# Macaron block on one core: an FFN tile moved ahead of the first down product, GpSimd's norm moved between product and sums, decays moved ahead of the conversions, the norm's copy moved to the end of the convolutions

## The chip, the cores and the metric

One NeuronCore of a Trainium2 chip runs the whole program. The metric is the device time of one execution in microseconds (us); the median over repeated runs counts. A profiled execution gives the trace from which all rows below are taken.

## The reference

The input x has 2 sequences of 512 tokens with 512 features. Three layers run one behind the other, each on a layernorm of x and each added to x: an FFN at half weight, a mamba mixer, the same FFN again at half weight.

```
x = x + 0.5 * ffn(layernorm(x))          # W dequantised from int4 groups, I = 1792
    ffn:  silu(x Wg) * (x Wu) @ Wd
x = x + mamba(layernorm(x))              # D = 1024 channels, N = 16 states, kernel 4, R = 32
    u, gate = x W_in ; u = silu(causal_conv4(u) + b)
    dt, B, C = rmsnorm of the three parts of u Wx ; delta = softplus(dt Wdt + bias)
    state = exp(delta A) * state + (delta u) B ; y = state . C      # step by step over tokens
    out = ((y + u D) * silu(gate)) W_out
x = x + 0.5 * ffn(layernorm(x))
```

## The kernel before

The 1024 tokens are cut into 4 chunks of 256 (chunks 0 and 1 are the first sequence). All weights of the FFN stay in the on-chip memory. Everything on the five engines is written out by hand, in order, with semaphores; each engine runs its own list and waits where it stands in it. The list goes through 16 **stages**, the same on every engine:

```
STAGES = [(1, 0), ("m", 0), (1, 1), ("m", 1), (1, 2), ("g", 0), ("m", 2), (2, 0), ("g", 1), (1, 3), ("m", 3), (2, 1), ("g", 2), (2, 2), ("g", 3), (2, 3)]
```

(1, c) and (2, c) are the FFN of chunk c, ("m", c) is the mamba stage up to the projections for dt, B and C, ("g", c) is the gate and the output projection. The state recurrence of a chunk is spread over the stages behind its mamba stage. Its unit is the **duo**: two channel slices and two states. A duo d is

- on ScalarE two *decays*, exp(delta A), into the PSUM tile dA (`decay(0)`, `decay(1)`, L561), each waiting for a scan of the duo before;
- on GpSimd the *product* (delta u) B (`weigh`, L404), two duos ahead of the sums;
- on VectorE four scans (L837), then the product with C (`times_c`, L850);
- on GpSimd two *sums* (`add_up`, L415 and L422).

There are 128 duos. PLAN says how many run in each stage: a count ahead of the first tile, one per tile, and for mamba stages two more behind. `PLAN["m", 1]` is `(1, [1, 1, 1, 1, 1, 1, 0, 0], [1, 1])`; that of ("m", 2) is the same, and ("m", 3) has 2 in its first two tiles.

An **FFN stage** has 14 tiles of 128 columns, written (it, s) with it = 0 to 6 and s = 0, 1. For each TensorE makes gate and up into the PSUM tile gu[s] (`gate_up`, 24 matmuls, L1112), ScalarE the tanh (L606), VectorE the two multiplications (L914, L923) into hT[s], and TensorE the down product into acc (`down`, 4 matmuls, L1126). Tile 2 of the diff's sense is (1, 0), the third one. In the four FFN stages behind a mamba stage (TAIL) the matmuls for delta (`deltas`, L1232, L1238) stand behind the first two gate_ups. They write into acc, so the first `down` there waits until ScalarE's eight softplus (`finish_mamba`, L757) have read it.

In a **mamba stage** of chunk 1 to 3 TensorE takes eight slices j: the input projection `in` j into acc (L1183), ScalarE's `conv_in` (three copies, L654 to L657), the convolution as matmuls with diagonals `taps` j (L1208), ScalarE's `conv_out` (bias, L675, and tanh, L677), VectorE's `silu` (L992), and two slices later the projection Wx (L1191). ScalarE also writes the start of y (`y_init`, L662) and at the end the squares for the rmsnorm (L699), which wait for the last L1191. TensorE's transposes for the next stage stand behind the last L1191.

The **layernorm** of a stage is VectorE's statistics (L798 to L806), GpSimd's power and shift (`norm_rstd`, L387 and L389), ScalarE's copy into xn (`normed`, L513), TensorE's transposes (L1085), and ScalarE's conversions out of PSUM into xT_f (`transposed`, L531 or L533). Stages in PREPARED get their norm inside the stage before; ("m", 1), ("m", 3) and (2, 3) do not.

Of the kernel before, what the change touches and what calls it, by code (L numbers as in the profile page):

```python
# [37 lines left out]
KH, IT, DT = H // P, I // P, D // P  # L38
# [23 lines left out]
STAGES = [(1, 0), ("m", 0), (1, 1), ("m", 1), (1, 2), ("g", 0), ("m", 2), (2, 0), ("g", 1), (1, 3), ("m", 3), (2, 1), ("g", 2), (2, 2), ("g", 3), (2, 3)]  # L62

NEXT = {("m", 0): (1, 1), ("m", 1): (1, 2), (1, 2): ("g", 0), ("g", 0): ("m", 2), ("m", 2): (2, 0), (2, 0): ("g", 1), ("g", 1): (1, 3), ("m", 3): (2, 1), (2, 1): ("g", 2), (2, 2): ("g", 3)}
PREPARED = list(NEXT.values())
# [30 lines left out]
NORM_AT = DT - 3  # L96
# [26 lines left out]
def behind(stage):  # L123
    return dict(zip(STAGES, STAGES[1:])).get(stage)
# [48 lines left out]
def macaron_kernel(nc, x_in, gq, gs, uq, us, dq, ds_, wstream, convw, convb, wx, lnw, wdt, dtb, a_in, dpar, bc_dram, y_out):  # L173
    with ExitStack() as ctx:
# [200 lines left out]
        @block.gpsimd  # L375
        def _(g):
            nc.gpsimd.memset(ident[:], 1.0).then_inc(id0_s, 1)
            g.wait_ge(id0_s, 1)
            nc.gpsimd.affine_select(out=ident[:], in_=ident[:], compare_op=ALU.is_equal, fill=0.0, base=0,
                                    pattern=[[-1, P]], channel_multiplier=1).then_inc(const_s, 1)  # L380
            nc.gpsimd.memset(neghalf[:], -0.5).then_inc(const_s, 1)
            g.wait_ge(const_s, 2)

            def norm_rstd(stage):
                m = STAGES.index(stage)
                g.wait_ge(var_s, TT * (m + 1))
                nc.gpsimd.tensor_tensor(rstd, var, neghalf[:, 0:TT], ALU.pow).then_inc(rstd_s, 1)  # L387
                g.wait_ge(rstd_s, m + 1)
                nc.gpsimd.tensor_tensor(shift, negmean, rstd, ALU.mult).then_inc(shift_s, 1)  # L389

            weighed, summed, opened = [0], [0], [0]

            def weigh():

                d = weighed[0]
                weighed[0] += 1
                c, p, jj, h = place(d)
                if jj == 0 and h == 0:
                    g.wait_ge(bc_s[p % 2], 32 * ((PASSES * c + p) // 2 + 1))
                if p == 0 and h == 0:  # L400
                    g.wait_ge(du_s, TURNS * c + jj + 1)
                if d >= 2:
                    g.wait_ge(scan_s, 2 * (d - 1))
                nc.gpsimd.tensor_tensor(wbuf[:, 2 * h:2 * h + 2, :, :],  # L404
                                        u2[:, c % 2, 2 * jj:2 * jj + 2, :].unsqueeze(2).to_broadcast([P, 2, QN, T]),
                                        bcr[:, p % 2, 0, QN * h:QN * h + QN, :].unsqueeze(1).to_broadcast([P, 2, QN, T]),
                                        ALU.mult).then_inc(w_s, 1)

            def add_up():

                d = summed[0]
                summed[0] += 1
                c, p, jj, h = place(d)
                g.wait_ge(z_s, d + 1)
                nc.gpsimd.tensor_tensor(zbuf[:, h, 0, :, :], zbuf[:, h, 0, :, :], zbuf[:, h, 1, :, :], ALU.add).then_inc(zz_s, 1)  # L415
                if p == 0 and h == 0:
                    g.wait_ge(yi_s, DT * c + 2 * jj + 2)
                g.wait_ge(zz_s, d + 1)
                if d:
                    g.wait_ge(sum_s, d)  # L420
                yj = y2[:, c % 2, 2 * jj:2 * jj + 2, :]
                nc.gpsimd.tensor_tensor(yj, yj, zbuf[:, h, 0, :, :], ALU.add).then_inc(sum_s, 1)  # L422

            def weigh_up_to(d):

                while weighed[0] < min(d, PER_CHUNK * opened[0]):
                    weigh()

            def duos(n):

                for _ in range(n):
                    weigh_up_to(summed[0] + 3)
                    add_up()

            def delta_u(c, jj):


                g.wait_ge(mx_s, DT * c + 2 * jj + 2)
                g.wait_ge(yi_s, DT * c + 2 * jj + 2)
                u = u2[:, c % 2, 2 * jj:2 * jj + 2, :]  # L440
                nc.gpsimd.tensor_tensor(u, u, delta2[:, c % 2, 2 * jj:2 * jj + 2, :], ALU.mult).then_inc(du_s, 1)

            def ffn(layer, c, nxt):
                stage = layer, c
                before, tiles = PLAN[stage]
                if stage not in PREPARED:
                    norm_rstd(stage)
                if stage == STAGES[0]:
                    up_low(0, 0)
                    up_low(1, 1)  # L450
                    for i in range(2, IT // 2):
                        up_low(i, 0)
                if OPENS.get(stage) == "head":
                    opened[0] += 1
                    delta_u(TAIL[stage], 0)
                    weigh_up_to(summed[0] + 2)
                    for jj in range(1, TURNS):
                        delta_u(TAIL[stage], jj)
                duos(before)
                for n in range(IT):  # L460
                    duos(tiles[n])
                    if n == 0 and nxt:
                        norm_rstd(nxt)
                    if OPENS.get(stage) == "tiles" and n < TURNS:
                        delta_u(TAIL[stage], n)
                    if OPENS.get(stage) == "tiles" and n == TURNS - 1:
                        opened[0] += 1
                        weigh_up_to(summed[0] + 2)

            def up_low(i, b):  # L470
                g.wait_ge(prep_hi[1], i + 1)
                nc.gpsimd.tensor_tensor(wu[:, 1, :, bass.ds(i * 256, 256)], stg_w[b][:, 1, :].rearrange("p (k o) -> p k o", k=KH),
                                        wu[:, 0, :, bass.ds(i * 256, 256)], ALU.subtract).then_inc(prep_lo[1], 1)

            def mamba(c, nxt):
                before, tiles, behind = PLAN["m", c]
                if ("m", c) not in PREPARED:
                    norm_rstd(("m", c))
                duos(before)
                for j in range(DT):  # L480
                    duos(tiles[j])
                    if j == NORM_AT:
                        norm_rstd(nxt)
                g.wait_ge(ms_s, 3 * (c + 1))
                if c:
                    g.wait_ge(sn_s, 3 * TT * c)
                nc.gpsimd.tensor_tensor(rms[:], ms[:], neghalf[:, :].rearrange("p (a b) -> p a b", a=3), ALU.pow).then_inc(rms_s, 1)
                for n in behind:
                    duos(n)

            def out(c, nxt):
                before, tiles = PLAN["g", c]
                if ("g", c) not in PREPARED:
                    norm_rstd(("g", c))
                duos(before)
                for n in range(DT):
                    duos(tiles[n])
                    if n == 0 and nxt:
                        norm_rstd(nxt)

            schedule(ffn, mamba, out)


        @block.scalar
        def _(act):
# [62 lines left out]
            def duos(n):  # L568

                for _ in range(n):  # L570
                    decay(0)
                    decay(1)
# [69 lines left out]

            def mamba(c, nxt):
                before, tiles, behind = PLAN["m", c]
                duos(min(before, 1))
                if ("m", c) not in PREPARED:
                    normed(("m", c))
                duos(max(before - 1, 0))
                transposed(("m", c))
                act.wait_ge(hz_s, c // PER_BATCH + 1)  # L650

                def lin_out(j, xs, lin):
# [11 lines left out]
                if by_pe(c):  # L664
# [16 lines left out]
                    if c >= 2:  # L681
                        act.wait_ge(used_s, base("g", c - 2) + 2 * DT)
                    for j in range(DT + 1):
                        if j < DT and tiles[j]:
                            decay(0)
                        if j < DT:
                            conv_in(j)
                        if j < DT and tiles[j]:
                            decay(1)
                        if j == NORM_AT + 2:  # L690
                            normed(nxt)
                        if j:
                            conv_out(j - 1)
                        if j < DT and tiles[j]:
                            duos(tiles[j] - 1)
                        if j >= 3:
                            y_init(j - 3)
                    act.wait_ge(wx_s, c + 1)
# [371 lines left out]
        def _(pe):  # L1070
# [25 lines left out]
            def ffn(layer, c, nxt):  # L1096
# [35 lines left out]
                last = IT // 2 - 1  # L1132
# [19 lines left out]
                        down(last - 1, s, 2 * last + 1)  # L1152
                    down(last, 0, 2 * last + 2)
                else:
                    down(0, 0, None)
                    for it in range(1, last):
                        gate_up(it, 0, None)
                        down(it - 1, 1, None)
                        gate_up(it, 1, None)
                        down(it, 0, None)  # L1160
# [140 lines left out]
```

## Time and profile before

| what | value |
|---|---|
| median of 3 runs (lowest, highest) | 1009.65 us (1006.08, 1012.43) |
| the profiled execution | 1010.13 us |
| its span, first to last instruction | 1008.4 us |
| mean granted TensorE clock | 0.912 of 2.4 GHz |
| busy: TensorE, VectorE, GpSimd, ScalarE | 82%, 72%, 67%, 42% |

The span and the execution's own time differ by 1.7 us, the work around the first and last instruction. The first 146 us unpack the weights and run chunk 0 up to its first product; duos run from there to about 892 us; the rest is FFN and output projection alone. Busy shares over the whole span say little here, since the stages have different limits.

### The profile page before, as it was taken

What the parts mean: (1) busy time and instruction counts of PE and PEld (TensorE: products, weight loads), DVE (VectorE), ACT (ScalarE), POOL (GpSimd) and SP (SyncE); (2) the same over time, 40 slices, a digit from 0 to 9 for tenths busy, and PEclk for the clock granted to TensorE, in tenths of its full rate; (3) what the DMA queues carried; (4) which work ended last, traced back from release to release, by engine and by line L of the source; (5) the groups of instructions that cost most, each with busy time, mean ns of one, the idle gap of its engine ahead of it and who ended that gap; (6) DMA issues with size and microseconds to landing.
All of it is one profiled execution on the core that took longest, in us unless ns stands there. A gap on an engine that the chain in (4) does not pass through costs nothing. (4 is left out here: it accounts for less than half of the span.)

```text
span 1008.4 us, 12715 instructions
## 1 busy us (share of the span) xinstructions
PE 828.9 (82%) x4296; PEld 574.3 (57%) x4296; DVE 723.4 (72%) x1298; ACT 424.5 (42%) x1018; POOL 675.5 (67%) x450
## 2 busy tenths in 40 slices
PE   3897779959699778859976799686899768999798
PEld 2665656637566445746644466475566446666565
DVE  5862629968569989777989699785499987962222
ACT  5421654336564435564443344364544434421100
POOL 3220029978679999958999699795599996940000
PEclk9998889969799989978999899777799888999799
DMA  9984220105110225410114201032101240004000
GB/s 310 330 277 170 82 85 1 43 11 167 34 39 4 61 80 163 115 44 1 42 69 130 69 26 43 26 88 55 59 26 43 84 147 1 1 7 141 1 1 21
DMA packets 45378, 78.02 MB, mean 77 GB/s; under 512 B 4449, under 2 KB 19041, under 8 KB 45313
## 3 DMA queue, kind: packets, MB, share of 16 engines
q1 hardware_dynamic: 40704, 60.43, 19.6%
q10 hardware_dynamic: 4608, 16.78, 4.9%
q8 instruction: 34, 0.56, 0.2%
q14 instruction: 32, 0.25, 0.1%
HBM read 72.87 MB, written 4.33 MB: 77 GB/s over the span
## 5 line engine op out<-in xcount | busy, mean ns | idle before, releaser
L404 POOL TENSOR_TENSOR scanbuf<-u,scanbuf 128x1024 f32<-128x1024 f32 x128 | 301.6, 2357 | 67.2 <-DVE st L837 46.4
L561 ACT ACTIVATE dA<-delta,a_sb 128x256 f32<-128x256 f32 x512 | 222.1, 469 | 228.7 <-DVE st L837 225.4
L1126 PE MATMUL acc<-wd,hT_f 128*128 128x512 f32 x448 | 222.3, 624 | 26.2 <-issue 13.1
L1112 PE MATMUL gu<-xT_f,wg 128*128 128x256 f16 x1344 | 179.8, 288 | 34.3 <-DVE xT_f L814 21.2
L1112 PEld LDWEIGHTS gu<-xT_f,wg 128*128 128x128 f16 x1344 | 137.2, 103 | 112.7 <-issue 69.1
L837 DVE TENSOR_TENSOR_SCAN st<-dA,carry,scanbuf 128x256 f32<-128x256 f32 x256 | 177.2, 742 | 28.4 <-POOL scanbuf L404 14.0
L837 DVE TENSOR_TENSOR_SCAN st<-dA,scanbuf 128x256 f32<-128x256 f32 x256 | 161.2, 682 | 48.7 <-ACT dA L561 25.5
L415 POOL TENSOR_TENSOR scanbuf<-scanbuf 128x512 f32<-128x512 f32 x128 | 162.5, 1270 | 18.5 <-DVE scanbuf L850 18.5
L1112 PE MATMUL gu<-xT_f,wu 128*128 128x256 f16 x1344 | 172.7, 280 | 0.0
L422 POOL TENSOR_TENSOR y<-y,scanbuf 128x512 f32<-128x512 f32 x128 | 162.3, 1268 | 10.9
L850 DVE TENSOR_TENSOR scanbuf<-st,scanbuf 128x1024 f32<-128x1024 f32 x128 | 156.7, 1224 | 5.1
L1112 PEld LDWEIGHTS gu<-xT_f,wu 128*128 128x128 f16 x1344 | 135.7, 101 | 19.6
L1126 PEld LDWEIGHTS acc<-wd,hT_f 128*128 128x128 f32 x448 | 79.3, 195 | 102.6 <-issue 74.0
L606 ACT ACTIVATE tbuf<-gu 128x256 f32<-128x256 f32 x112 | 41.6, 371 | 157.8 <-PE gu L1112 157.8
L914 DVE SCALAR_TENSOR_TENSOR tbuf<-tbuf,gu 128x256 f32<-128x256 f32 x112 | 45.9, 410 | 78.8 <-ACT tbuf L606 78.8
L1250 PE MATMUL gu<-xT_f,stream 128*128 128x256 f32 x256 | 68.1, 420 | 27.3 <-DVE y L1054 25.2
L1183 PE MATMUL acc<-xT_f,stream 128*128 128x256 f32 x256 | 71.7, 433 | 16.2 <-ACT hist L657 13.2
L1250 PEld LDWEIGHTS gu<-xT_f,stream 128*128 128x128 f32 x256 | 52.5, 211 | 46.4 <-issue 34.5
L1183 PEld LDWEIGHTS acc<-xT_f,stream 128*128 128x128 f32 x256 | 52.8, 215 | 29.9 <-ACT hist L657 18.0
L387 POOL TENSOR_TENSOR ln<-ln,neghalf 128x2 f32<-128x2 f32 x16 | 11.4, 712 | 85.6 <-DVE ln L806 85.6
L1085 PE MATMUL gu<-ident,xn 128*128 128x128 f32 x128 | 26.1, 372 | 50.4 <-ACT xn L513 40.8
L923 DVE SCALAR_TENSOR_TENSOR hT_f<-tbuf,gu 128x256 f32<-128x256 f32 x112 | 47.1, 421 | 16.7 <-PE acc L1126 13.0
(83 smaller groups left out, 665.9 us busy)
## 6 DMA issues: line engine op xcount, KB each, us to landing
stream<-in_wstream SPq DMA_DIRECT2D x96, 256.0 KB, 2.7
scanbuf<-bc_scratch ACTq DMA_DIRECT2D x32, 512.0 KB, 4.8
stream<-diag_scratch SPq DMA_DIRECT2D x24, 256.0 KB, 2.6
scanbuf<-in_gate_q SPq DMA_DIRECT2D x6, 512.0 KB, 5.6
scanbuf<-in_gate_s SPq DMA_DIRECT2D x6, 512.0 KB, 6.7
scanbuf<-in_up_q SPq DMA_DIRECT2D x6, 512.0 KB, 7.2
scanbuf<-in_up_s SPq DMA_DIRECT2D x6, 512.0 KB, 8.2
y<-in_down_q SPq DMA_DIRECT2D x12, 256.0 KB, 4.1
```

The costliest lines, as they stand in the source:

```text
L404: nc.gpsimd.tensor_tensor(wbuf[:, 2 * h:2 * h + 2, :, :], u2[:, c % 2, 2 * jj:2 * jj + 2, :].unsqueeze(2).to_broadcast([P, 2, QN, T]), bcr ...
L415: nc.gpsimd.tensor_tensor(zbuf[:, h, 0, :, :], zbuf[:, h, 0, :, :], zbuf[:, h, 1, :, :], ALU.add).then_inc(zz_s, 1)
L422: nc.gpsimd.tensor_tensor(yj, yj, zbuf[:, h, 0, :, :], ALU.add).then_inc(sum_s, 1)
L561: ins = nc.scalar.activation(dA[s][:, i, :], delta2[:, c % 2, 2 * jj + s, :], ACT.Exp, scale=a_sb[:, p, 2 * jj + s, QN * h + i:QN * h + i ...
L837: ins = nc.vector.tensor_tensor_scan(st[:, s, i, :], dA[s][:, i, :], wbuf[:, 2 * h + s, i, :], init, ALU.mult, ALU.add)
L850: nc.vector.tensor_tensor(zbuf[:, h, :, :, :].rearrange("p n s t -> p s n t"), st[:, :, :, :], bcr[:, p % 2, 1, QN * h:QN * h + QN, :].uns ...
L914: nc.vector.scalar_tensor_tensor(tbuf[:, s, :], tbuf[:, s, :], 1.0, gu[s][:, 0, :], ALU.add, ALU.mult).then_inc(a_s, 1)
L923: nc.vector.scalar_tensor_tensor(hT[:, s, :], tbuf[:, s, :], 0.5 * SH / (SX * SW) ** 2, gu[s][:, 1, :], ALU.mult, ALU.mult).then_inc(h_s, 1)
L1112: ins = nc.tensor.matmul(gu[s][:, which, :], w[:, a, k, bass.ds(it * 256 + s * P, P)], xT16[:, b, k, :], start=(k == 0 and a == b), stop=( ...
L1126: ins = nc.tensor.matmul(acc[tt][:, :], hT[:, s, tt * P:(tt + 1) * P], tile(wd, it * 2 + s), start=starts, stop=ends)
L1183: ins = nc.tensor.matmul(out_, w[:, k * P:(k + 1) * P], xT[:, k, :], start=(k == 0), stop=(k == KH - 1))
L1250: ins = nc.tensor.matmul(gu[j % 2][:, 0, :], w[:, k * P:(k + 1) * P], xT[:, k, :], start=(k == 0), stop=(k == KH - 1))
```

## The change

Four moves in the hand-written order; no instruction is added or removed.

1. TensorE, FFN stages behind a mamba stage: gate_up of tile (1, 0) comes ahead of the first down product.
2. GpSimd: a norm that falls to a tile with a duo goes between that duo's product and its sums; a norm that stood at the head of the next stage goes into the last duo of the stage before.
3. ScalarE, head of a mamba stage whose tile 0 has a duo: `decay(0)` comes ahead of the two conversions and `decay(1)` right behind them; both stood around `conv_in(0)`.
4. ScalarE, end of a mamba stage of chunks 1 to 3: the norm's copy comes behind the last `conv_out` and no longer ahead of `conv_out(6)`.

```diff
-            def duos(n):
+            def duos(n, norm=None):
-                for _ in range(n):
+                for i in range(n):
                     weigh_up_to(summed[0] + 3)
+                    if norm and i == n - 1:
+                        norm_rstd(norm)
                     add_up()
+                if norm and not n:
+                    norm_rstd(norm)
...
+                late = behind(stage) if behind(stage) not in PREPARED else None
                 for n in range(IT):
-                    duos(tiles[n])
-                    if n == 0 and nxt:
-                        norm_rstd(nxt)
+                    duos(tiles[n], {0: nxt, IT - 1: late}.get(n))
...
                 for j in range(DT):
-                    duos(tiles[j])
-                    if j == NORM_AT:
-                        norm_rstd(nxt)
+                    duos(tiles[j], nxt if j == NORM_AT else None)
...
                     normed(("m", c))
-                duos(max(before - 1, 0))
+                if tiles[0]:
+                    decay(0)
                 transposed(("m", c))
+                if tiles[0]:
+                    decay(1)
...
                     for j in range(DT + 1):
-                        if j < DT and tiles[j]:
+                        if 0 < j < DT and tiles[j]:
                             decay(0)
                         if j < DT:
                             conv_in(j)
-                        if j < DT and tiles[j]:
+                        if 0 < j < DT and tiles[j]:
                             decay(1)
-                        if j == NORM_AT + 2:
-                            normed(nxt)
                         if j:
                             conv_out(j - 1)
                         if j < DT and tiles[j]:
                             duos(tiles[j] - 1)
+                        if j == DT:
+                            normed(nxt)
...
-                    down(0, 0, None)
-                    for it in range(1, last):
+                    if (layer, c) not in TAIL:
+                        down(0, 0, None)
+                    gate_up(1, 0, None)
+                    if (layer, c) in TAIL:
+                        down(0, 0, None)
+                    down(0, 1, None)
+                    gate_up(1, 1, None)
+                    down(1, 0, None)
+                    for it in range(2, last):
```

On TensorE, in the FFN stage (1, 2) behind mamba stage 1, the order from the second gate and up on is before (ssmT is the input of the delta matmuls, wd the down weights):

```order
L1112 MATMUL gu1<-xT_f,wu 128x256 x12
L1238 MATMUL acc1<-ssmT,wdt_sb 128x256 x2
L1238 MATMUL acc0<-ssmT,wdt_sb 128x256 x2
L1126 MATMUL acc0<-wd,hT_f 128x512
L1126 MATMUL acc1<-wd,hT_f 128x512
L1112 MATMUL gu0<-xT_f,wg 128x256 x12
L1112 MATMUL gu0<-xT_f,wu 128x256 x12
```

and after the change:

```order
L1111 MATMUL gu1<-xT_f,wu 128x256 x12
L1245 MATMUL acc1<-ssmT,wdt_sb 128x256 x2
L1245 MATMUL acc0<-ssmT,wdt_sb 128x256 x2
L1111 MATMUL gu0<-xT_f,wg 128x256 x12
L1111 MATMUL gu0<-xT_f,wu 128x256 x12
L1125 MATMUL acc0<-wd,hT_f 128x512
L1125 MATMUL acc1<-wd,hT_f 128x512
```

The 24 matmuls of tile (1, 0) into gu0 now stand between the delta matmuls and the first down product.

On ScalarE, at the head of mamba stage 2, the order is before (the first two rows are the last duo ahead of the stage's tiles):

```order
L561 ACTIVATE dA1<-delta2,a_sb 128x256 x2
L548 DMA scanbuf<-bc_scratch 128x1024 x2
L533 ACTIVATE xT_f<-gu0 128x4x128
L533 ACTIVATE xT_f<-gu1 128x4x128
L561 ACTIVATE dA0<-delta2,a_sb 128x256 x2
L654 ACTIVATE ur<-hist 128x3
L656 ACTIVATE ur<-acc0 128x256
L657 ACTIVATE hist<-acc0 128x3
L561 ACTIVATE dA1<-delta2,a_sb 128x256 x2
```

and after the change:

```order
L557 ACTIVATE dA1<-delta2,a_sb 128x256 x2
L544 DMA scanbuf<-bc_scratch 128x1024 x2
L557 ACTIVATE dA0<-delta2,a_sb 128x256 x2
L529 ACTIVATE xT_f<-gu0 128x4x128
L529 ACTIVATE xT_f<-gu1 128x4x128
L557 ACTIVATE dA1<-delta2,a_sb 128x256 x2
L653 ACTIVATE ur<-hist 128x3
L655 ACTIVATE ur<-acc0 128x256
L656 ACTIVATE hist<-acc0 128x3
```

The decay into dA0 moved ahead of the conversions into xT_f, and the one into dA1 ahead of the three copies of conv_in.

On ScalarE, at the end of mamba stage 2, from conv_in(7) on, before:

```order
L657 ACTIVATE hist<-acc0 128x3
L513 ACTIVATE xn<-x,ln 128x512 x2
L675 ACTIVATE gu0<-gu0,convb_sb 128x256
L677 ACTIVATE u2<-gu0 128x256
L662 ACTIVATE y2<-u2,dh_sb 128x256
L675 ACTIVATE gu1<-gu1,convb_sb 128x256
L677 ACTIVATE u2<-gu1 128x256
L662 ACTIVATE y2<-u2,dh_sb 128x256
L699 ACTIVATE tbuf<-acc1 128x128
```

and after the change:

```order
L656 ACTIVATE hist<-acc0 128x3
L674 ACTIVATE gu0<-gu0,convb_sb 128x256
L676 ACTIVATE u2<-gu0 128x256
L661 ACTIVATE y2<-u2,dh_sb 128x256
L674 ACTIVATE gu1<-gu1,convb_sb 128x256
L676 ACTIVATE u2<-gu1 128x256
L509 ACTIVATE xn<-x,ln 128x512 x2
L661 ACTIVATE y2<-u2,dh_sb 128x256
L698 ACTIVATE tbuf<-acc1 128x128
```

The norm's copy into xn moved behind both exits of the convolution. GpSimd's norm in the same place moved from behind the sums of the last duo to ahead of them.

## Rows read from the trace of the kernel before

**Rows 1.** Stretches: busy per engine (instructions), granted clock, DMA share, GB/s.

```profile
146.00:887.00 741.00, 610.67 (x3105) 421.27 (x3103) 609.52 (x1081) 344.80 (x838) 641.61 (x420) 0.90 0.19 58
887.00:1008.40 121.40, 110.51 (x597) 74.68 (x596) 36.27 (x78) 15.29 (x36) 8.68 (x9) 0.95 0.12 35
389.80:391.80 2.00, 1.99 (x8) 1.44 (x8) 2.00 (x4) 0.87 (x2) 1.26 (x1) 1.00 0.84 321
656.70:660.30 3.60, 3.59 (x9) 2.88 (x10) 3.00 (x6) 1.89 (x6) 3.60 (x3) 0.50 0.00 0
```

**Rows 2.** Costliest groups: GpSimd's three instructions of a duo; busy us, mean ns, idle ahead.

```profile
L404 POOL TENSOR_TENSOR scanbuf<-u,scanbuf 128x1024 f32<-128x1024 f32 x128 | 301.6, 2357 | 67.2 <-DVE st L837 46.4
...
L415 POOL TENSOR_TENSOR scanbuf<-scanbuf 128x512 f32<-128x512 f32 x128 | 162.5, 1270 | 18.5 <-DVE scanbuf L850 18.5
L422 POOL TENSOR_TENSOR y<-y,scanbuf 128x512 f32<-128x512 f32 x128 | 162.3, 1268 | 10.9
```

**Rows 3.** Timeline, end of mamba stage 1: start, us, engine, [idle ahead and releaser].

```profile
253.95 1.95 PE L1208 MATMUL gu<-ur,stream 128*128 128x256 f32 x8
...
256.20 0.71 POOL L387 TENSOR_TENSOR ln<-ln,neghalf 128x2 f32<-128x2 f32 x1
...
259.83 0.44 ACT L675 ACTIVATE gu<-gu,convb_sb 128x256 f32<-128x256 f32 x1
260.30 0.38 ACT L677 ACTIVATE u<-gu 128x256 f32<-128x256 f32 x1
260.58 0.50 ACT L662 ACTIVATE y<-u,dh_sb 128x256 f32<-128x256 f32 x1
262.35 0.28 ACT L699 ACTIVATE tbuf<-acc 128x128 f32<-128x128 f32 x1 [1.26 <-PE acc L1191]
```

**Rows 4.** Timeline, ends of mamba stages 2 and 3.

```profile
423.53 1.95 PE L1208 MATMUL gu<-ur,stream 128*128 128x256 f32 x8
...
432.57 0.28 ACT L699 ACTIVATE tbuf<-acc 128x128 f32<-128x128 f32 x1 [1.26 <-PE acc L1191]
...
687.51 1.95 PE L1208 MATMUL gu<-ur,stream 128*128 128x256 f32 x8
...
692.63 1.52 ACT L513 ACTIVATE xn<-x,ln 128x512 f32<-128x512 f32 x2 [6.34 <-POOL ln L389]
...
697.69 0.28 ACT L699 ACTIVATE tbuf<-acc 128x128 f32<-128x128 f32 x1 [1.26 <-PE acc L1191]
```

**Rows 5.** Timeline, heads of mamba stages 1 and 3.

```profile
210.12 0.14 DVE L806 TENSOR_SCALAR ln<-mv 128x1 f32<-128x1 f32 x1
...
214.29 1.52 ACT L513 ACTIVATE xn<-x,ln 128x512 f32<-128x512 f32 x2 [7.55 <-POOL ln L389]
...
640.45 0.14 DVE L806 TENSOR_SCALAR ln<-mv 128x1 f32<-128x1 f32 x1
...
642.35 1.52 ACT L513 ACTIVATE xn<-x,ln 128x512 f32<-128x512 f32 x2 [5.27 <-POOL ln L389]
...
649.57 0.20 ACT L654 ACTIVATE ur<-hist 128x3 f32<-128x3 f32 x1 [2.93 <-PE acc L1183]
...
658.23 0.42 DVE L992 SCALAR_TENSOR_TENSOR u<-u,gu 128x256 f32<-128x256 f32 x1 [0.60 <-ACT u L677]
```

**Rows 6.** Timeline, head of mamba stage 2, ScalarE.

```profile
388.67 1.08 ACT L533 ACTIVATE xT_f<-gu 128x512 f32<-128x512 f32 x2 [1.70 <-PE gu L1085]
390.90 0.87 ACT L561 ACTIVATE dA<-delta,a_sb 128x256 f32<-128x256 f32 x2 [1.14 <-DVE st L837]
```

**Rows 7.** Timeline, FFN stages behind mamba stages 1, 2 and 3.

```profile
283.12 2.89 PE L1126 MATMUL acc<-wd,hT_f 128*128 128x512 f32 x4 [2.46 <-issue]
...
289.83 0.42 DVE L914 SCALAR_TENSOR_TENSOR tbuf<-tbuf,gu 128x256 f32<-128x256 f32 x1 [3.79 <-ACT tbuf L606]
...
466.48 2.36 POOL L404 TENSOR_TENSOR scanbuf<-u,scanbuf 128x1024 f32<-128x1024 f32 x1 [3.59 <-DVE st L837]
...
722.89 4.65 POOL L404 TENSOR_TENSOR scanbuf<-u,scanbuf 128x1024 f32<-128x1024 f32 x2 [10.17 <-DMA scanbuf<-bc_scratch]
```

More of the change, by code:

```diff
@@ L445, in ffn @@
                 before, tiles = PLAN[stage]
-                if stage not in PREPARED:
+                if stage == STAGES[0]:
                     norm_rstd(stage)
-                if stage == STAGES[0]:
                     up_low(0, 0)
@@ L476, in mamba @@
                 before, tiles, behind = PLAN["m", c]
-                if ("m", c) not in PREPARED:
-                    norm_rstd(("m", c))
                 duos(before)
                 for j in range(DT):
-                    duos(tiles[j])
-                    if j == NORM_AT:
-                        norm_rstd(nxt)
+                    duos(tiles[j], nxt if j == NORM_AT else None)
                 g.wait_ge(ms_s, 3 * (c + 1))
@@ L492, in out @@
                 before, tiles = PLAN["g", c]
-                if ("g", c) not in PREPARED:
-                    norm_rstd(("g", c))
+                late = behind(("g", c)) if behind(("g", c)) not in PREPARED else None
                 duos(before)
                 for n in range(DT):
-                    duos(tiles[n])
-                    if n == 0 and nxt:
-                        norm_rstd(nxt)
+                    duos(tiles[n], {0: nxt, DT - 1: late}.get(n))
             schedule(ffn, mamba, out)
@@ L644, in mamba @@
                 before, tiles, behind = PLAN["m", c]
-                duos(min(before, 1))
+                duos(before)
                 if ("m", c) not in PREPARED:
                     normed(("m", c))
-                duos(max(before - 1, 0))
+                if tiles[0]:
+                    decay(0)
                 transposed(("m", c))
+                if tiles[0]:
+                    decay(1)
                 act.wait_ge(hz_s, c // PER_BATCH + 1)
```

## The prediction

> **What bounds the kernel now.** I read the table of stretches first, for where each engine is busy. While duos run, from 146 to 887 us, GpSimd is busy 641.6 of 741 us and VectorE 609.5; behind that TensorE is busy 110.5 of 121.4 us [rows 1]. So the end is TensorE's alone, and it starts when the recurrence is through. Then the costliest groups: a duo costs GpSimd 2.36 + 1.27 + 1.27 = 4.90 us [rows 2], and 128 of them 627 us. GpSimd has about 99 us of holes in that stretch, and the time of the kernel is its work and these holes. No hole lies inside the long runs of tiles; they are at the stage boundaries, where it waits for VectorE, and VectorE there for ScalarE or TensorE. What shortens such a boundary shifts everything behind it, as long as GpSimd's own list has a hole there. The timelines of the boundaries therefore carry the sum; all four moves act there and nowhere else.
>
> **Ends of the mamba stages 1 to 3 (copy last, norm ahead of the sums).** In stage 1 GpSimd's norm starts at 256.20, and ScalarE has stood for it ahead of conv_out(6). The two conv_outs come only then, the second at 259.83, although the last taps ended at 253.95 + 1.95 = 255.90; the square for the rmsnorm follows at 262.35 [rows 3]. After the change conv_out(7) starts at 255.9 and takes 0.44 + 0.38 and a gap, 0.85 together; the norm then no longer stands in front, and its own start moves by the two sums, 2.54 us [rows 2], to 253.7, ahead of that. The copy takes 1.52 [rows 5], one y_init 0.50, so the square stands at 255.90 + 0.85 + 1.52 + 0.50 = 258.77: **3.58 us** earlier. VectorE's silu(7) and TensorE's last projection lie beside the copy. The same counting in stage 2 gives 425.48 + 2.87 = 428.35 against 432.57, **4.22 us**, and in stage 3 689.46 + 2.87 = 692.33 against 697.69, **5.36 us** [rows 4]; there the copy could not have started before 692.63 - 2.54 = 690.09, just ahead of the end of conv_out(7) at 690.31. Behind the square every step follows in a chain (decays, conversions, rmsnorm, gate and up), and GpSimd has no duo to do, so this goes through whole. Sum 13.2. Bounds: if the norm's place alone counted, 2.5 each, 7.6 together; above, the idle time of TensorE there could also let it stay at its upper clock level, which I price at nothing.
>
> **First gate and up ahead of down (stages (1, 2) and (2, 0)).** Behind mamba stage 1 TensorE stands 2.46 us for ScalarE's softplus before the first down; the gate and up of tile (1, 0) come after it, and VectorE then stands 3.79 us for their tanh at 289.83 [rows 7]. With the 24 matmuls in front the tanh is ready while VectorE is still in the scan ahead, so the whole 3.79 goes. The second multiplication still needs hT[0] free, that is the down product; this one starts when the softplus ends, as before, and is through before VectorE comes to it. Behind mamba stage 2 the same wait shows at GpSimd, 3.59 us at 466.48 [rows 7]; I take that, since GpSimd is the one with the fuller list. Behind mamba stage 3 the first product waits 10.17 us for the load of B and C [rows 7], and behind stage 0 it is the same; there TensorE's order sets nothing, and I take 0. Sum 7.4; bounds 3.6 (one of the two shows) and 7.6.
>
> **Heads of the mamba stages 1 and 3 (unprepared norms).** In stage 1 ScalarE stands 7.55 us for the norm, whose variances are there at 210.26; the two sums move behind it, so the copy at 214.29 starts **2.54 us** earlier [rows 2, 5]. The decay pulled ahead of the conversions runs while TensorE transposes. In stage 3 the variances come at 640.59, later than the product; the norm can follow them, with 1.07 us to the copy as before, so the copy comes at about 641.6, 0.7 us earlier than 642.35. What more there is comes from the decays: both of tile 0 no longer stand behind conv_in(0) at 649.57, and the tile has a second duo. From 648.8 on I count for ScalarE four decays at 0.87 [rows 6] (3.5), two sets of three copies at an estimated 0.6, a wait of an estimated 0.5 for a scan and one conv_out of 0.85, which puts the first silu at about 654.9 against 658.23 [rows 5]: **3.4 us**. Bounds for stage 3: 0.7 (the norm alone) and 4.1.
>
> **Head of mamba stage 2 (a loss).** Here the norm is prepared, so the conversions start at 388.67 as soon as the transposes are there. The decay that now stands in front of them waits for VectorE's scan of the duo ahead and starts at 390.90 [rows 6]; VectorE comes to that scan late, since it first adds the output projection into x. So the conversions move to 390.90 + 0.87 = 391.77, **3.10 us** later, and TensorE's first input projection with them. TensorE has nothing to do in these 3.1 us, between its transposes and the projection. At granted clock 1.00 (2.4 GHz) the 8 matmuls of such a projection take 1.99 us; behind an idle gap in stage 3, at 0.50 (1.2 GHz), 3.60 [rows 1]. I take one group at the lower level, 1.6 more: 4.7 us lost. Bounds 3.1 (none) and 6.3 (two groups).
>
> The Trainium skill (TensorE: Matmul & The Clock Gate, Why this matters for your kernels) warns against idle gaps between bursts of matmuls because the clock then drops to half. By that rule the gap costs the lower level, as I took it; without it the sum would be 1.6 better. The row at 656.7 agrees with the rule, its granted clock being 0.50; the rule speaks against putting the decay in front.
>
> **The sum.** 13.2 + 7.4 + 2.5 + 3.4 - 4.7 = 21.8 us. All other moved norms stand in tiles without a duo, so nothing changes; in (2, 2) GpSimd's norm may stand a little for the variances, which I price at 0, since it waits for VectorE right behind anyway. Against the profiled execution of 1010.13 (span 1008.4 and 1.7 around it; 0.05% above the median 1009.65) this gives 988.3, so **988 us**. With the good ends (7.6 for the tails, 4.1 and -3.1 for the heads) the gain is 24.3, and with about 3 more, an estimate, for a clock that stays up at the three ends it is 27, which gives 983; with the bad ends (3.6, 0.7 and -6.3) and the ends of the mamba stages whole it is 13.7, which gives 996. The measurement of this kernel can tell about 1%, 10 us, from no change: three runs spread over 6.
>
> **Rivals.**
> 1. Only the ends count. GpSimd's 4.90 per duo takes over at once: behind mamba stages 1 and 2 VectorE is ahead by more than it lags, and what it gains there GpSimd does not take up. Then tails and heads give nothing, the loss in stage 2 stays: 13.2 - 4.7 = 8.5, **1001.6 us**, within 1%. Against it: the 3.59 us are a hole in GpSimd's own list [rows 7]. Chance 0.11.
> 2. The hold in stage 2 is hidden, because the stage ends on something else (GpSimd's late sums): the full 26.5, **983.6 us**. For it: GpSimd lags VectorE in the mamba stages. Against it: in rows 4 the end hangs on conv_out, not on GpSimd, once the norm is moved. Chance 0.12, inside the range.
> 3. Slower: TensorE does not get its clock back. In stage 2 the gap starts a phase at 1.2 GHz in which each slice's `in` and `taps` take 3.6 instead of 2.0 and leave the gaps that keep it there; a slice then takes 7.2 us and some 1.3 of waits (an estimate), 8.5 instead of the 4.9 of its duo [rows 2], 3.6 more for each of 7 slices, 25 us. It decides from about 6 slices on; with it in stage 2 alone the time is about 1013, with stage 3 as well **1038 us**. For it: the stretch at 656.7 with 0.50. Against it: the mean of the whole duo stretch is 0.90 [rows 1], so such phases end. Chance 0.04 for over 1% slower.
>
> **How the numbers follow.** The forecast has 0.73 (with its own range 983 to 996), rival 1 0.11, rival 2 0.12, rival 3 0.04. Faster by over 1% are the forecast and rival 2, 0.85; within 1% rival 1, 0.11; slower 0.04. The range from 982 to 999 leaves out rival 1, rival 3 and a little beyond the bounds at either end.
>
> **What would show it.** In the changed trace ScalarE's copy at the ends of the mamba stages stands behind the last conv_out with next to no wait for GpSimd, and the square comes about 4.8 us after the start of the last taps, where it is 8.4, 9.0 and 10.2 in rows 3 and 4; the first tanh of tile (1, 0) in (1, 2) and (2, 0) keeps VectorE waiting under 0.5 us and GpSimd's holes there (3.59, and its like in (1, 2)) are gone; in mamba stage 2 the conversions wait for a decay, and the first `in` group runs at 0.50. The prediction is wrong if a new wait of more than 2 us shows at VectorE in a tail (the down product late), if the conversions in stages 1 or 3 wait for a decay too, or if GpSimd's holes merely move to the next boundary.

## The result and the profile after

The changed kernel takes 985.69 us (median of four runs, 981.73 to 988.81) beside 1009.36 for the kernel before on the same chip: ratio 0.9753, 95% interval 0.9727 to 0.9779, faster. Timed again in a later comparison it took 988.22 beside 1011.65, ratio 0.9768 (0.9741 to 0.9795). The two differences are 23.7 and 23.4 us; 21.8 were predicted. The profiled execution is the quickest of the first four, 981.73 with a span of 980.0, so it shows 28.4 against the profiled execution of before.

The table of stretches of the changed kernel, the duo stretch and what lies behind it, answers to [rows 1]:

```profile
146.00:858.60 712.60, 595.85 (x3094) 411.75 (x3094) 609.97 (x1081) 344.21 (x839) 641.31 (x420) 0.92 0.19 59
858.60:980.00 121.40, 110.56 (x596) 74.74 (x596) 36.13 (x78) 15.27 (x36) 8.60 (x9) 0.95 0.12 35
```

With the cut at the same distance from the end, the stretch behind the duos is what it was (121.4 us, TensorE busy 110.56), and all 28.4 us come out of the duo stretch: 741 became 712.6, with GpSimd as busy as before (641.31, was 641.61). What went is holes. GpSimd's groups of the changed kernel show which, beside [rows 2] (the last row is the power of the rmsnorm, which GpSimd runs once behind each mamba stage):

```profile
L404 POOL TENSOR_TENSOR scanbuf<-u,scanbuf 128x1024 f32<-128x1024 f32 x128 | 301.8, 2358 | 49.2 <-DVE st L836 29.5 <-DMA scanbuf<-bc_scratch 19.7
L415 POOL TENSOR_TENSOR scanbuf<-scanbuf 128x512 f32<-128x512 f32 x128 | 162.6, 1270 | 17.5 <-DVE scanbuf L849 17.5
...
L486 POOL TENSOR_TENSOR rms<-ms,neghalf 128x6 f32<-128x6 f32 x4 | 5.3, 1330 | 14.0 <-DVE ms L1021 14.0
```

The product's wait for VectorE's scan fell from 46.4 to 29.5 us; one product takes what it took (2358 ns, was 2357). The other 19.7 us are waits for the load of B and C, 20.7 before; no move of the change is aimed at them. The wait for the mean squares ahead of the power fell too, from 27.8 to 14.0 us: these are the ends of the mamba stages.

**Ends of the mamba stages.** The timeline of the end of stage 1 in the changed kernel (start, us, engine, line, operation; in brackets the idle time ahead and its releaser), beside [rows 3]:

```profile
248.91 0.71 POOL L387 TENSOR_TENSOR ln<-ln,neghalf 128x2 f32<-128x2 f32 x1 [0.26 <-DVE ln L805]
248.94 1.95 PE L1215 MATMUL gu<-ur,stream 128*128 128x256 f32 x8
...
250.93 0.45 ACT L674 ACTIVATE gu<-gu,convb_sb 128x256 f32<-128x256 f32 x1 [0.91 <-PE gu L1215]
...
251.69 1.51 ACT L509 ACTIVATE xn<-x,ln 128x512 f32<-128x512 f32 x2
...
253.50 0.26 ACT L698 ACTIVATE tbuf<-acc 128x128 f32<-128x128 f32 x1
```

The copy stands behind the last conv_out and waits for nobody; the square comes 4.56 us after the start of the last taps, where it was 8.40. Stages 2 and 3 show 4.56 and 4.55 (were 9.04 and 10.18).

**Head of stage 2.** ScalarE in the changed kernel, beside [rows 6]: the conversions now stand behind a decay that waits 3.84 us for a scan.

```profile
377.15 0.87 ACT L557 ACTIVATE dA<-delta,a_sb 128x256 f32<-128x256 f32 x2 [3.84 <-DVE st L836]
377.96 1.06 ACT L529 ACTIVATE xT_f<-gu 128x512 f32<-128x512 f32 x2
```

**Tails.** Behind stage 1 the two down products now run after the gate and up of tile (1, 0), and VectorE's first multiplication of that tile no longer waits (in [rows 7] it waited 3.79 us):

```profile
270.77 1.48 PE L1111 MATMUL gu<-xT_f,wg 128*128 128x256 f16 x12
...
273.40 3.60 PE L1125 MATMUL acc<-wd,hT_f 128*128 128x512 f32 x8
...
275.32 0.36 ACT L602 ACTIVATE tbuf<-gu 128x256 f32<-128x256 f32 x1
276.12 0.41 DVE L913 SCALAR_TENSOR_TENSOR tbuf<-tbuf,gu 128x256 f32<-128x256 f32 x1
```

### The profile page after: what moved, and what is told of

It reads as the page before. It is cut to its first block and busy times, and to the rows that moved or that the text cites. A ratio compares the mean times of both kernels' runs of the same rounds, so it can differ in the third digit from the quotient of the medians.

```text
span 980.0 us, 12715 instructions
## 1 busy us (share of the span) xinstructions
PE 812.9 (83%) x4296; PEld 564.6 (58%) x4296; DVE 723.7 (74%) x1298; ACT 423.9 (43%) x1018; POOL 674.0 (69%) x450
## 5 line engine op out<-in xcount | busy, mean ns | idle before, releaser
L404 POOL TENSOR_TENSOR scanbuf<-u,scanbuf 128x1024 f32<-128x1024 f32 x128 | 301.8, 2358 | 49.2 <-DVE st L836 29.5
L1125 PE MATMUL acc<-wd,hT_f 128*128 128x512 f32 x448 | 222.2, 625 | 24.2 <-DVE hT_f L922 20.7
L1111 PE MATMUL gu<-xT_f,wg 128*128 128x256 f16 x1344 | 175.6, 283 | 38.3 <-DVE xT_f L813 25.0
L1111 PEld LDWEIGHTS gu<-xT_f,wg 128*128 128x128 f16 x1344 | 134.6, 101 | 111.7 <-issue 67.2
L836 DVE TENSOR_TENSOR_SCAN st<-dA,carry,scanbuf 128x256 f32<-128x256 f32 x256 | 177.3, 743 | 26.6 <-POOL scanbuf L404 12.9
L1257 PE MATMUL gu<-xT_f,stream 128*128 128x256 f32 x256 | 65.9, 410 | 25.7 <-DVE y L1053 25.5
```

Of the source, the lines that this page charges most:

```text
L404: nc.gpsimd.tensor_tensor(wbuf[:, 2 * h:2 * h + 2, :, :], u2[:, c % 2, 2 * jj:2 * jj + 2, :].unsqueeze(2).to_broadcast([P, 2, QN, T]), bcr ...
L836: ins = nc.vector.tensor_tensor_scan(st[:, s, i, :], dA[s][:, i, :], wbuf[:, 2 * h + s, i, :], init, ALU.mult, ALU.add)
L1111: ins = nc.tensor.matmul(gu[s][:, which, :], w[:, a, k, bass.ds(it * 256 + s * P, P)], xT16[:, b, k, :], start=(k == 0 and a == b), stop=( ...
L1125: ins = nc.tensor.matmul(acc[tt][:, :], hT[:, s, tt * P:(tt + 1) * P], tile(wd, it * 2 + s), start=starts, stop=ends)
L1257: ins = nc.tensor.matmul(gu[j % 2][:, 0, :], w[:, k * P:(k + 1) * P], xT[:, k, :], start=(k == 0), stop=(k == KH - 1))
```

## The experiments

Times are medians; each is compared with runs of the kernel before on its own chip (1009 to 1012). "Head" below is the time from the start of the last x update to the first silu, "end" the time from the start of the last taps to the square, both read from the timelines.

**The two halves of the end, alone and together.** First the copy alone:

```diff
-                        if j == NORM_AT + 2:
-                            normed(nxt)
                         if j:
                             conv_out(j - 1)
...
+                        if j == DT:
+                            normed(nxt)
```

> The kernel before, with the norm's copy of a mamba stage behind the last conv_out alone; GpSimd's norm stays behind the two sums. Worked out from the trace of before: the copy starts when GpSimd's norm is through (257.28, 427.50, 692.63), then 1.52 for the copy and 0.50 for a y_init, so the square comes 3.05, 3.05 and 3.04 us earlier: 9.1 in all, about 1000.5. Rival (the copy in front was not what held the conv_outs; the norm's place on GpSimd is the whole gain): 0 to 2, about 1008.

Measured: 998.32 us, ratio 0.9882 (0.9853 to 0.9910), 12.9 less where 9.1 were expected: the ends give 10.2, and 2.0 come in (2, 1), of which below. In stage 3 of this kernel ScalarE's copy now waits for GpSimd's norm and for nothing else:

```profile
687.34 1.52 ACT L513 ACTIVATE xn<-x,ln 128x512 f32<-128x512 f32 x2 [1.92 <-POOL ln L389]
688.76 0.49 ACT L662 ACTIVATE y<-u,dh_sb 128x256 f32<-128x256 f32 x1
689.16 0.25 ACT L699 ACTIVATE tbuf<-acc 128x128 f32<-128x128 f32 x1
```

Then GpSimd's norms alone (the hunks of the diff in GpSimd's program, nothing else):

> The kernel before, with GpSimd's norms moved alone (between the product and the sums); ScalarE's copy stays ahead of the two conv_outs, the decays and TensorE's order stay. My theory: the copy comes by the two sums, 2.54 us, earlier at each of the three ends, and the conv_outs with it, as the taps end 2.8 to 4.8 us before them: 7.6; the head of stage 1 gives 2.5 more (with its second input group at the full clock 4.2), stage 3's head 0.7: 10.8 to 12.5, about 998. Rival (the norm has to wait for VectorE's variances in the new place, so half is lost): 5, about 1004. Copy and norm overlap: one alone gives 9.1, the other 7.6 at the ends, both together 13.2, not 16.7.

Measured: 997.42, ratio 0.9875 (0.9843 to 0.9907), 13.8 less where 10.8 to 12.5 were expected; the rival, half of it lost, is out. And both together, without the decays and TensorE's move:

> The kernel before, with GpSimd's norm move and the copy last together, without the decays in front and without TensorE's move. Worked out: ends 13.2 (not 9.8 + 9.6, since copy and norm overlap), the head of stage 1 2.7 to 4.2, stage 3's head 0.4 to 0.7: 16.5 to 18, and some 2 to 3 for groups behind the three ends that now run at 2.4 GHz: about 990 to 993. Rival (the two add up, 12.9 + 13.8 by their medians): about 983.

Measured: 989.55, ratio 0.9785 (0.9755 to 0.9814). The parts in the timelines (us; head and end of stages 1 / 2 / 3):

| kernel | head | end |
|---|---|---|
| before | 21.74 / 9.74 / 20.82 | 8.40 / 9.04 / 10.18 |
| copy last alone | 21.81 / 9.74 / 20.73 | 5.14 / 5.74 / 6.58 |
| norms alone | 17.28 / 9.73 / 20.39 | 5.65 / 5.95 / 7.63 |
| both | 17.46 / 9.74 / 20.41 | 4.56 / 4.56 / 4.55 |
| decays alone | 20.14 / 16.26 / 18.10 | 8.38 / 8.11 / 9.25 |
| changed kernel | 17.53 / 13.48 / 17.73 | 4.56 / 4.56 / 4.55 |
| changed kernel, second profile | 17.52 / 15.78 / 17.71 | 4.55 / 4.56 / 4.56 |

Copy and norm overlap, as expected: at the three ends the copy alone gives 10.2 us, the norms alone 8.4, both 13.95. The rival by which they add up is out: by their medians the both-kernel would take about 983 (985 beside its own runs of the kernel before) and takes 989.55. The norms alone also give all that the changed kernel gains at the head of stage 1.

**The decays in front, alone.**

```diff
-                duos(min(before, 1))
+                duos(before)
                 if ("m", c) not in PREPARED:
                     normed(("m", c))
-                duos(max(before - 1, 0))
+                if tiles[0]:
+                    decay(0)
                 transposed(("m", c))
+                if tiles[0]:
+                    decay(1)
```

(and `0 < j` instead of `j` in the conditions of the two decays in the loop)

> The kernel before, with the decays of tile 0 in front of the conversions alone, in all three mamba stages. My theory: stage 1 nothing (its decay runs while TensorE transposes, but the norm's copy is as late as before), stage 2 loses 3.7 to 4.7 as in the changed kernel, stage 3 gains about 2.7 (its two sets of decays no longer stand behind the first tile): a net loss of 1 to 2 us, about 1011 to 1012 beside 1010. Rival (the decays are a gain wherever they stand, the lost time in stage 2 is hidden by GpSimd): 2.7 gained, about 1007.

Measured: 1013.86, ratio 1.0020 (0.9998 to 1.0042): no gain by themselves, and the rival (2.7 gained) is out. The table has the parts: 1.6 and 2.7 gained at the heads of stages 1 and 3, 6.5 lost at the head of stage 2. For stage 1 nothing was expected; the 1.6 are taken up below.

**Is the hold in stage 2 paid for?** The changed kernel with the old order in stage 2:

```diff
-                if tiles[0]:
+                lead = int(("m", c) not in PREPARED)
+                if lead and tiles[0]:
                     decay(0)
                 transposed(("m", c))
-                if tiles[0]:
+                if lead and tiles[0]:
                     decay(1)
...
-                        if 0 < j < DT and tiles[j]:
+                        if lead <= j < DT and tiles[j]:
```

> The changed kernel, except that in mamba stage 2, whose norm is prepared, tile 0's decays stand where they stood before: decay(0) behind the conversions, decay(1) behind conv_in(0). My theory (the hold is real and goes through): the conversions no longer wait for a decay there, the first silu of stage 2 comes 9.7 us after the start of the last x update instead of 13.5, and everything behind is about 3.7 us earlier: about 982.0 by medians, ratio to the kernel before near 0.973. Rival (the hold is hidden, since the stage ends on GpSimd's sums or GpSimd takes up the time anyway): the first silu comes earlier, but GpSimd's sums at the end of stage 2 stand where they did, and the time stays at 985.7.

And the changed kernel once more:

> The changed kernel once more, unchanged, beside the version with the old order in mamba stage 2, so that both stand against the same runs of the kernel before. If the hold in stage 2 goes through: about 0.976 of the kernel before, 3 to 4 us above that version (982.8). If the hold is hidden: the same as that version within 1 us, 0.972. In its trace the first input group of stage 2 again runs at 1.2 GHz behind the wait for the decay (about 3.4 us).

Measured: 982.81 without the hold, ratio 0.9720 (0.9692 to 0.9749), and 988.22 with it, 0.9768 (0.9741 to 0.9795). The intervals still touch, so the times alone only lean to the hold being paid for. The timelines settle it: without the hold the head of stage 2 is 9.74 again, and from the last x update to the square at the stage's end it takes 39.91 us, beside 43.67 and 45.95 in the two profiles of the changed kernel. What the head loses, 3.7 and 6.0, is still missing at the end of the stage. The second profile of the changed kernel loses more there than the first. TensorE's timeline of that profile, the first two input groups of stage 2:

```profile
382.95 3.78 PE L1190 MATMUL acc<-xT_f,stream 128*128 128x256 f32 x8 [3.74 <-ACT xT_f L529]
387.59 3.78 PE L1190 MATMUL acc<-xT_f,stream 128*128 128x256 f32 x8 [0.85 <-ACT hist L656]
```

Its granted clock inside the two groups is 0.50, that is 1.2 GHz. In the first profile of the changed kernel the first of them took 3.40 us, at 0.59, and the second 1.99, at 1.00. The hold is the same in both (3.84 and 3.85 us of wait); what differs by 2.3 us, 13.48 against 15.78, is the clock.

**What of the loss is the clock?** The changed kernel with TensorE's gap filled by transposes of the identity, whose result nobody reads:

```diff
+            def fill(n):
+
+                for i in range(n):
+                    nc.tensor.transpose(acc[0][:, 0:P], ident[:], ident[:])
+
...
                 transposes(("m", c))
-                pe.wait_ge(xhi_s, TT * (STAGES.index(("m", c)) + 1))
                 acc_last = [s for s in STAGES[:STAGES.index(("m", c))] if s[0] != "m"]
                 pe.wait_ge(x_s, updates(*acc_last[-1]))
+                if c and ("m", c) in PREPARED:
+                    fill(20)
+                pe.wait_ge(xhi_s, TT * (STAGES.index(("m", c)) + 1))
```

> The changed kernel, with 20 extra transposes of the identity (their result is not used) on TensorE in the head of mamba stage 2, between the x update and the wait for the conversions that the decay holds up. My theory: of the loss in this stage (2.8 to 5.1 us in two profiles of the changed kernel) 3.0 are the wait for the decay and the rest is the first one or two input groups at 1.2 GHz, because TensorE stood idle ahead of them; with the gap filled both groups take 1.99 us and the loss is 3.0, the time 1 to 2 us under the changed kernel (about 985 to 987). Rival (the level has nothing to do with the gap): the groups stay at 3.4 to 3.8 us and the time is that of the changed kernel or, with the filler in the way, 1 us more.

Measured: 984.07, ratio 0.9726 (0.9704 to 0.9748), 1.6 and 4.2 under the two medians of the changed kernel; the intervals overlap, so the timeline has to decide. TensorE's there:

```profile
375.23 1.04 PE L1084 MATMUL gu<-ident,xn 128*128 128x128 f32 x8
376.77 2.41 PE L1090 MATMUL acc<-ident 128*128 128x128 f32 x20 [0.51 <-DVE x L898]
380.00 1.99 PE L1197 MATMUL acc<-xT_f,stream 128*128 128x256 f32 x8 [0.82 <-ACT xT_f L529]
382.85 1.99 PE L1197 MATMUL acc<-xT_f,stream 128*128 128x256 f32 x8 [0.85 <-ACT hist L656]
```

The granted clock is 1.00 in the filler and in both groups, the hold as long as ever (3.85), and the head 12.08. So the hold itself costs 12.08 - 9.74 = 2.3 us, and the clock behind the gap of 3.7 us another 1.4 or 3.7, one group or two. The Trainium skill (TensorE: Matmul & The Clock Gate, Why this matters for your kernels) advises against idle gaps between bursts of matmuls because the clock drops to half; this pair of runs agrees (0.50 in both groups behind the gap of 3.74 us in the second profile of the changed kernel, 1.00 in both behind the filler).

**TensorE's move alone.** The kernel before with the last hunk of the diff:

> The kernel before, with TensorE's move alone (gate and up of tile (1, 0) in front of the first down behind a mamba stage). My theory: 3.79 us in (1, 2) and 3.59 us in (2, 0), nothing in (1, 1) and (2, 1), where GpSimd waits for the load of B and C; 7.4 in all, about 1002. Rival one (VectorE is ahead of GpSimd, one of the two shows): 3.6, about 1006. Rival two (the tails give back nothing, GpSimd's duos take over): 0, about 1009.

Measured: 1004.28, ratio 0.9932 (0.9909 to 0.9954), 7.0 less. GpSimd's duos behind stages 1 and 2 come 3.92 and 3.65 us earlier across the two tails, 3.79 and 3.59 were expected, and the two other tails give nothing. Both rivals are out. In (1, 2) of this kernel:

```profile
282.70 3.60 PE L1126 MATMUL acc<-wd,hT_f 128*128 128x512 f32 x8
...
284.62 0.36 ACT L606 ACTIVATE tbuf<-gu 128x256 f32<-128x256 f32 x1
...
285.42 0.41 DVE L914 SCALAR_TENSOR_TENSOR tbuf<-tbuf,gu 128x256 f32<-128x256 f32 x1
```

**A version that beats both.** The rows of the changed kernel left one large wait, 10.51 us in (1, 1) and 9.16 in (2, 1), for the load of B and C:

```profile
145.25 4.65 POOL L404 TENSOR_TENSOR scanbuf<-u,scanbuf 128x1024 f32<-128x1024 f32 x2 [10.51 <-DMA scanbuf<-bc_scratch]
```

```profile
695.49 2.34 POOL L404 TENSOR_TENSOR scanbuf<-u,scanbuf 128x1024 f32<-128x1024 f32 x1 [9.16 <-DMA scanbuf<-bc_scratch]
```

The load is issued only behind the second set of four softplus; on top of the old order in stage 2 it was put behind the first:

```diff
-                if half:
+                if not half:
                     stored[0] += 1
                     load_bc()
```

> The version with the old order in mamba stage 2, with one more edit outside the change: the load of B and C is issued behind the first four softplus (half 0) instead of the last four (half 1). In (1, 1) and (2, 1) GpSimd's first product waits for that load, issued at 138.74 and 690.38 in the changed kernel and landed at 145.25 and 695.49; behind the first four softplus (134.17 and 685.76) it would be issued 4.6 us earlier in each. My theory (the load alone ends those waits): 9 us less, about 974. Rival (the decays, the first product of delta and u or the store of B and C are just behind it): 0 to 4, about 979 to 983.

Measured: 968.31 (967.65 to 969.04), ratio 0.9575 (0.9554 to 0.9596): 14.5 less than 982.81, more than the 9 expected. GpSimd's first products of (1, 1) and (2, 1) in this version:

```profile
143.03 4.66 POOL L404 TENSOR_TENSOR scanbuf<-u,scanbuf 128x1024 f32<-128x1024 f32 x2 [5.02 <-DMA scanbuf<-bc_scratch]
```

```profile
684.11 2.35 POOL L404 TENSOR_TENSOR scanbuf<-u,scanbuf 128x1024 f32<-128x1024 f32 x1 [3.93 <-DMA scanbuf<-bc_scratch]
```

The wait is 5.5 and 5.2 us shorter, 10.7 together. Most of the rest, 3.9 us by GpSimd's duos, lies between the heads of stages 1 and 3, at places where the profile without this edit has groups at 1.2 GHz and this one has them at 2.4 (the last gate group ahead of stage 2 took 3.41 us there and 1.96 here); I did not tie those to the edit.

**More filling.** On that version, the gaps ahead of the gate and up behind stages 1 to 3 (28 transposes of the identity) and in the heads of stages 1 and 3 (16) were filled:

> The version with the old order in stage 2 and the early load of B and C (968.3), with extra transposes of the identity on TensorE (their result is not used): 28 ahead of the gate and up behind mamba stages 1 to 3, where TensorE stands some 5 us for the conversions, and 16 ahead of the transposes of mamba stages 1 and 3. My theory: gate and up of tile (0, 0) then take 1.48 + 1.47 us instead of 2.7 + 2.0 to 2.8 behind each of the three stages (1.7 to 2.6 each, on the path to the deltas), and the first input group of stages 1 and 3 1.99 instead of 3.5 to 3.7 (1.5 each): 6 to 10 us less, 958 to 962. Rival (the filler itself runs at 1.2 GHz, 0.24 us each, and stands in the way): 0 to 6 us more, 968 to 974.

> The same with the extra transposes ahead of the gate and up behind mamba stages 1 to 3 alone, not in the heads. My theory: 5 to 7 us less than 968.3, 961 to 963. Rival (the filler runs at 1.2 GHz and delays the gate and up by up to 2 us in each of three places): 968 to 974.

Measured: 967.20 (ratio 0.9549, 0.9524 to 0.9574) and 969.91 (0.9588, 0.9571 to 0.9605) beside 968.31: no difference that can be told. The filler itself ran at 2.4 GHz behind all three stages in both profiles (28 transposes in 3.22 us, granted clock 1.00), against the rival. The gate and up behind it did so behind two stages of three: the granted clock was 1.00 there, but 0.61 behind stage 2 in the profile with all gaps filled and 0.62 behind stage 1 in that with the tails alone filled. Behind stage 1 with all gaps filled (the first group took 2.74 in the version without filling):

```profile
252.29 3.22 PE L1091 MATMUL acc<-ident 128*128 128x128 f32 x28
257.51 1.48 PE L1119 MATMUL gu<-xT_f,wg 128*128 128x256 f16 x12 [2.00 <-DVE xT_f L814]
258.83 1.36 PE L1119 MATMUL gu<-xT_f,wu 128*128 128x256 f16 x11
```

In the heads the 16 transposes did not do it: the first input group of stages 1 and 3 took 3.59 and 3.61 us, where 1.99 was expected. So neither theory holds as written. Where the groups were raised the time came back: with all gaps filled 1.6 us behind stage 1 and 2.7 behind stage 3, counted in GpSimd's duos. But other groups lost it: in the profile with the tails alone filled, both input groups of stage 1's head took 3.78 us (one took 3.47, the other 1.99 without), 2.7 us later; and in either of them GpSimd's duos gave back 2 us at the start of (2, 2), behind gate groups that took 5.38 us for 16 matmuls where 4.04 were taken without filling. Why these groups lose the clock in one profile and keep it in another stays open.

## Why the prediction was right, and where it was off

The frame holds: GpSimd's holes at the boundaries set the time, and what shortens a boundary goes through to the end. The kernel lost 23.4 to 23.7 us by medians, 21.8 were forecast. That the two are so near is in part luck: three terms were off by 0.8 to 1.7, and the clock moved other places by 1 us and more, up and down. By the terms (us gained; measured in the two profiles of the changed kernel):

| term | predicted | measured |
|---|---|---|
| ends of stages 1 / 2 / 3 | 3.58 / 4.22 / 5.36 | 3.84 / 4.48 / 5.63 |
| tails (1, 2) / (2, 0) | 3.79 / 3.59 | 3.91 and 3.53 / 3.62 and 3.61 |
| head of stage 1 | 2.54 | 4.21 and 4.22 |
| head of stage 2 | -4.7 | -3.74 and -6.04 |
| head of stage 3 | 3.4 | 3.09 and 3.11 |
| sum | 21.8 | 25.0 and 22.4 |

Of the 3.4 that the first profile has beyond its sum, 0.8 lie ahead of the first duo and 0.9 in (2, 1); the rest is spread over the stages between. In the second profile the spans differ by 22.3, nearly its sum, but only because what the table leaves out cancels: by GpSimd's duos 1.4 are lost ahead of the first duo and 1.4 behind stage 2, and 0.9 to 1.1 gained in (2, 1) and at the starts of (1, 3) and (2, 2) each.

**Ends.** Right in mechanism and size; the square stands 4.56 behind the start of the taps where 4.82 was worked out. That the norm had to move with the copy is shown by the copy alone, 3.6 instead of 5.63 in stage 3.

**Tails.** Right for the wait that the move is about: VectorE's wait for the tanh of tile (1, 0) went from 3.79 us to nothing in (1, 2) and from 4.92 to 0.64 in (2, 0), GpSimd's holes there went with it, and rival 1 (only the ends count) falls. In (2, 0) another wait grew. Before, the up of tile (0, 0) behind stage 2 took 1.56 us:

```profile
440.83 1.56 PE L1112 MATMUL gu<-xT_f,wu 128*128 128x256 f16 x12
```

In the changed kernel it takes 2.77, at a granted clock of 0.50, and the scan behind it waits 2.96 us for a decay where it waited 1.65:

```profile
426.41 2.77 PE L1111 MATMUL gu<-xT_f,wu 128*128 128x256 f16 x12
...
435.26 0.76 DVE L836 TENSOR_TENSOR_SCAN st<-dA,carry,scanbuf 128x256 f32<-128x256 f32 x1 [2.96 <-ACT dA L557]
...
451.07 0.42 DVE L913 SCALAR_TENSOR_TENSOR tbuf<-tbuf,gu 128x256 f32<-128x256 f32 x1 [0.64 <-ACT tbuf L602]
```

That costs 1.4 us in either profile. TensorE's move is not its cause: with the copy alone and with the norms alone the up took 2.77 as well, and in the version with the early load, which has the move, 1.56.

**Head of stage 1.** The step that missed: I let only the two sums (2.54) go through. The other 1.7 is TensorE's clock. Before, the second input group took 3.73 us:

```profile
222.43 3.73 PE L1183 MATMUL acc<-xT_f,stream 128*128 128x256 f32 x8 [0.77 <-ACT hist L657]
```

In the changed kernel it takes 1.99:

```profile
219.15 1.99 PE L1190 MATMUL acc<-xT_f,stream 128*128 128x256 f32 x8 [0.85 <-ACT hist L656]
```

It took 1.99 with the norms alone too, but also with the decays alone, where the norm stands as before (this is the 1.6 gained there), and 3.78 with the tails filled, where the norm is moved. So what raises this group is not shown. That the clock could change at a head for the better stood in the prediction only for the ends.

**Head of stage 2.** The hold came where it was put (conversions 2.95 later; 3.10 predicted) and is paid for, so rival 2 is out. The composition was off. The hold costs 2.3: before, conv_out(0) stood behind a decay of tile 1 that waited 1.56 us for a scan, and with the hold that decay no longer waits. The clock costs 1.4 or 3.7 where I took one group at 1.6; a whole group at the lower level costs 1.79 (3.78 against 1.99), since the 3.60 of [rows 1] is the length of the stretch, which ends before its group. That -4.7 lies between the two profiles is luck. Rival 3, slices that stay at 1.2 GHz for the whole stage, did not come: it ends after two groups.

**Head of stage 3.** Right within 0.3: 0.4 from the norm, 2.7 from the decays, each alone in its own kernel.

**The load of B and C.** I gave the tail (2, 1) nothing, since it waits for the load. It gained 0.9: the load is issued behind softplus, softplus waits for TensorE, and TensorE's gate and up of tile (0, 1) there took, before,

```profile
710.60 2.72 PE L1112 MATMUL gu<-xT_f,wg 128*128 128x256 f16 x12
713.11 1.95 PE L1112 MATMUL gu<-xT_f,wu 128*128 128x256 f16 x12
```

and take in the changed kernel

```profile
684.81 1.49 PE L1111 MATMUL gu<-xT_f,wg 128*128 128x256 f16 x12
686.13 1.47 PE L1111 MATMUL gu<-xT_f,wu 128*128 128x256 f16 x12
```

The wait that I took as fixed by a transfer depends on when its issue comes up in ScalarE's list, as the version with the early load shows.

## What to carry to other kernels

When the engine that sets the time has holes at stage boundaries only, read each boundary's timeline, count the chain behind the last producer, and add the boundaries up; here this gave 21.8 for 23.5, with errors of up to 1.7 in single terms that partly cancelled. An instruction pulled ahead of a step pays only where its own inputs are ready earlier than that step's: the same two decays gain 2.7 us where the norm is late (stage 3) and lose 3.7 to 6.5 where the norm is prepared (stage 2). A wait for a load is worth following back to the place where the load is issued: moving that place by one line made the version that beats both kernels.

## What the hardware showed

TensorE's clock moves single terms by as much as a term is worth. Eight matmuls of an input group take 1.99 us at 2.4 GHz and up to 3.78 at 1.2; behind a gap of 3.7 us the first group runs at or near the lower level in both profiles of the changed kernel (3.40 and 3.78), the second in one of them, and neither when the gap was filled. Filling other gaps raised gate and up behind two stages of three, but not the first input group of a head (3.59 and 3.61), and left other groups at 1.2 GHz, with no gain in the total. The same group can stand at either level in two profiles of one kernel (1.99 and 3.78), so a difference of 2 us at one boundary between single profiles of two kernels need not come from their order.
